# Score halves in two PSUM banks, node parts and queries in one bank each, and a new order of picks in a graph and product-key kernel

## The edit

Each head's two score halves go to two banks and the second no longer waits for the first. The steady node parts share bank 3, and the queries of two heads share bank 7; ScalarE copies the first of a pair only when both are done. Two picks of each head come ahead of the scores. In head 1 the transposes of the sums come before those of the rows, and the W3 products before the scores. The fillers go from 12 and 6 to 2 and 3.

```diff
-        steady = Work(A, MU, XN, aT, xnT3, MX, x2n, xfn, sty, mvy, lvy, banks[3], banks[2])
+        steady = Work(A, MU, XN, aT, xnT3, MX, x2n, xfn, sty, mvy, lvy, banks[3], banks[3])
...
-        q_bank = (banks[7], banks[4])
-        s_bank = banks[5:7]
+        q_bank = banks[7]
+        q_bank0 = (banks[3], banks[7])
+        s_bank = (banks[5:7], (banks[2], banks[4]))
+
+        def query_out(tq, h):
+
+            if static(tq) and tq == 0:
+                return q_bank0[h % 2][:, 0:R]
+            return q_bank[:, 128 * (h % 2):128 * (h % 2) + R]
...
-                    act.wait_ge(f_q, q + 1)
+                    act.wait_ge(f_q, q + 1 if static(tq) and tq == 0 else q + 2 - h % 2)
...
                     for h in range(HEADS):
                         if look and h == 1:
                             transposed(t + 1)
                         if node and h == 1:
-                            node_first(t + 2)
+                            node_agg(t + 2)
+                        if node and h == 4:
+                            node_h(t + 2)
+                        if look and h == 6:
+                            exps(t + 2)
+                        for j in range(h * TOPK, h * TOPK + 2):
+                            diagonal(j)
+                        if node and h == 1:
+                            node_xn(t + 2)
                         if look and 1 <= h <= 4:
                             look_up_head(t + 1, 2 * h - 2)
                             look_up_head(t + 1, 2 * h - 1)
...
                 def node_Tx(u, w=steady):
                     rows_landed(pe, u)
-                    free(pe, m_y1, u)
+                    if not static(u) or u >= 2:
+                        pe.wait_ge(m_aT, u + 1)
                     transposes(w.px, w.XN[:, 0, :]).then_inc(m_Tx, 1)
 
                 def node_T(u, w=steady):
                     pe.wait_ge(m_ag, u + 1)
-                    free(pe, m_hT, u)
+                    free(pe, m_y1, u)
                     transposes(w.pt, w.A[:, 0, :]).then_inc(m_T, 1)
...
                 def node_T2(u, w=steady):
+                    pe.wait_ge(m_x, u + 1)
                     pe.wait_ge(m_h, u + 1)
                     transposes(w.pt, w.MX).then_inc(m_T2, 1)
...
-                    need(pe, f_qs, q - 1)
+                    if static(tq) and tq == 0:
+                        need(pe, f_qs, q - 1)
+                        if h % 2 == 0:
+                            pe.wait_ge(m_y1, 1)
+                    else:
+                        pe.wait_ge(f_qs, q - h % 2)
...
                         half = slice(HALF * a, HALF * (a + 1))
-                        if a:
-                            pe.wait_ge(f_s, 2 * q + 1)
-                        pe.matmul(s_bank[h % 2][0:R, NKEYS * a:NKEYS * (a + 1)], qh[half, h % 2, 0:R],
+                        pe.matmul(s_bank[h % 2][a][0:R, 0:NKEYS], qh[half, h % 2, 0:R],
                                          keys[half, NKEYS * h:NKEYS * (h + 1)], start=True, stop=True).then_inc(f_s, 1)
...
-                keep_clock(12)
+                keep_clock(2)
...
-                keep_clock(6)
+                keep_clock(3)
...
                         if node and h == 4:
                             node_T2(t + 2)
-                        if look and 1 <= h <= 4:
-                            for part in (queries, scores):
-                                part(t + 1, 2 * h - 2)
-                                part(t + 1, 2 * h - 1)
+                        if look and 2 <= h <= 4:
+                            queries(t + 1, 2 * h - 2)
+                            queries(t + 1, 2 * h - 1)
+                        for j in range(h * TOPK, h * TOPK + 2):
+                            weighted(j)
+                        if node and h == 1:
+                            node_Tx(t + 2)
+                        if look and h == 1:
+                            queries(t + 1, 0)
+                            queries(t + 1, 1)
                         if node and h == 1:
                             node_w3x(t + 2)
                             node_w3(t + 2)
+                        if look and 1 <= h <= 4:
+                            scores(t + 1, 2 * h - 2)
+                            scores(t + 1, 2 * h - 1)
                         if node and h == 4:
                             node_w4(t + 2)
...
+                        for j in range(h * TOPK + 2, (h + 1) * TOPK):
+                            weighted(j)
```

More of the change, by code:

```diff
@@ L601, in look_up_head @@
                     q = tq * HEADS + h
-                    act.wait_ge(f_q, q + 1)
+                    act.wait_ge(f_q, q + 1 if static(tq) and tq == 0 else q + 2 - h % 2)
                     need(act, f_s, 2 * (q - 1))
-                    act.activation(qh[:, h % 2, 0:R], q_bank[h % 2][:, 0:R], ACT.Identity,
+                    act.activation(qh[:, h % 2, 0:R], query_out(tq, h), ACT.Identity,
                                    bias=bqc[:, h:h + 1]).then_inc(f_qs, 1)
@@ L608, in transposed @@
                     act.wait_ge(f_T, tq + 1)
-                    act.activation(xqT[:, :, 0:R], by_chunk(banks[4]), ACT.Copy).then_inc(f_xT, 1)
+                    act.activation(xqT[:, :, 0:R], by_chunk(q_bank), ACT.Copy).then_inc(f_xT, 1)
                 def keep_xf(tq, s, w=steady):
@@ L622, in exps @@
                     act.activation(ex[:, lo:hi], ex[:, lo:hi], ACT.Exp).then_inc(f_e, 1)
-                def node_first(u):
-                    node_xn(u)
-                    node_agg(u)
                 node_xn(0, first)
@@ L654, in tile, with diagonal @@
                     t = 2 * i + s
+                    def diagonal(j):
+                        act.wait_ge(f_in, t * PICKS + j + 1)
+                        if not static(t) or t * PICKS + j >= DSLOTS:
+                            act.wait_ge(f_pe, t * PICKS + j - DSLOTS + 1)
+                        act.activation(dg[:, j % DSLOTS, 0:R], ident[0:R, 0:R], ACT.Relu,
+                                       scale=inner[:, s, j:j + 1]).then_inc(f_dg, 1)
                     for h in range(HEADS):
@@ L671, in tile @@
                                 node_log(t + 2)
-                            if h == 4:
-                                node_h(t + 2)
                             if h in (6, 7):
                                 node_norm(t + 2, h - 6)
[L676 to L683, removed]
+                        for j in range(h * TOPK + 2, (h + 1) * TOPK):
+                            diagonal(j)
                 run_tiles(act, tile)
@@ L739, in look_up_head @@
                     for a in range(2):
-                        sc = s_bank[h % 2][0:R, NKEYS * a:NKEYS * (a + 1)]
+                        sc = s_bank[h % 2][a][0:R, 0:NKEYS]
                         dve.max(out=top[:, h, a, :], in_=sc).then_inc(f_m, 1)
                     for a in range(2):
-                        sc = s_bank[h % 2][0:R, NKEYS * a:NKEYS * (a + 1)]
+                        sc = s_bank[h % 2][a][0:R, 0:NKEYS]
                         wait_alone(dve, f_m, 2 * q + a + 1)
@@ L894, in transposed @@
                     need(pe, f_qs, tq * HEADS)
-                    transposes(banks[4], w.xf).then_inc(f_T, 1)
+                    transposes(q_bank, w.xf).then_inc(f_T, 1)
                 def queries(tq, h):
@@ L899, in queries @@
                     pe.wait_ge(f_xT, tq + 1)
-                    need(pe, f_qs, q - 1)
+                    if static(tq) and tq == 0:
[4 more added lines that the diff above has]
+                        pe.wait_ge(f_qs, q - h % 2)
                     for k in range(KC):
-                        last = pe.matmul(q_bank[h % 2][:, 0:R], wq[:, k, 128 * h:128 * (h + 1)], xqT[:, k, 0:R],
+                        last = pe.matmul(query_out(tq, h), wq[:, k, 128 * h:128 * (h + 1)], xqT[:, k, 0:R],
                                          start=(k == 0), stop=(k == KC - 1))
@@ L946, in tile, with weighted @@
                     t = 2 * i + s
+                    def weighted(j):
+                        pe.wait_ge(f_dg, t * PICKS + j + 1)
+                        if j == 0:
+                            need(pe, f_o, t - 1)
+                        pe.matmul(banks[s][0:R, :], dg[:, j % DSLOTS, 0:R], ring[j % RING][:, D:2 * D],
+                                  start=(j == 0), stop=(j == PICKS - 1)).then_inc(f_pe, 1)
                     for h in range(HEADS):
@@ L950, in tile @@
                         if node and h == 1:
-                            node_Tx(t + 2)
                             node_T(t + 2)
```

## What the kernel has to compute

```python
# node part of the first layer, after messages were summed into agg
u = mish(concat([x, agg]) @ W3 + b3)
y = x + u @ W4 + b4
y = layernorm(y) * gamma + beta            # added to the input: x2
# second layer, on xf = layernorm(x2)
q = (xf @ Wq + bq).reshape(-1, 8, 128)
s1 = q[..., :64] @ keys[:, 0].T            # 256 scores per head and half
s2 = q[..., 64:] @ keys[:, 1].T
# top 8 of each half, top 8 of the 64 sums -> 64 picks per row
inner = einsum('bd,bhkd->bhk', xf, w_down[indices])
vals = relu(inner) * softmax(scores)
out = x2 + einsum('bhk,bhkd->bd', vals, w_up[indices])
```

## The kernel as it stood

| | before |
|---|---|
| time, median of 3 | 1969.33 us (1962.94 to 1970.31) |
| profiled execution's own time | 1970.19 us |
| its span | 1966.8 us |
| mean granted TensorE clock | 0.964 |
| PE busy | 1769.2 us, 90% |
| DVE busy | 1432.6 us, 73% |
| ACT busy | 1088.9 us, 55% |
| POOL busy | 1352.8 us, 69% |

### One profiled run, no edit

The page is one execution under the profiler, slowest core; times in us unless marked ns, Lnnn a source line. Parts: engine busy times, 40 slices in busy tenths (PEclk is TensorE's granted clock), DMA queues, the critical chain, the costliest instruction groups (busy, mean ns, idle before and its releaser), DMA issues.

```text
span 1966.8 us, 26542 instructions
## 1 busy us (share of the span) xinstructions
PE 1769.2 (90%) x5230; PEld 814.0 (41%) x5230; DVE 1432.6 (73%) x3470; ACT 1088.9 (55%) x1769; POOL 1352.8 (69%) x1180
## 2 busy tenths in 40 slices
PE   7859999999999999999869998989798979898887
PEld 3324444444444444444335454535353435344321
DVE  2167888888788888887376878787778777878854
ACT  2167999999999999998213333333333333333322
POOL 2066888888888888886146577767676767676775
PEclk9979999999999999999979999999999989999899
DMA  8396888888888888887259799989898989898997
GB/s 302 124 309 126 168 168 169 168 171 170 169 168 169 169 170 172 168 168 139 43 224 372 294 396 368 398 322 405 334 390 315 399 340 382 312 400 318 391 394 311
DMA packets 175543, 515.09 MB, mean 262 GB/s; under 512 B 21871, under 2 KB 33006, under 8 KB 175312
## 3 DMA queue, kind: packets, MB, share of 16 engines
q0 software_dynamic: 144992, 473.51, 77.5%
q1 hardware_dynamic: 28032, 36.13, 5.3%
q10 hardware_dynamic: 2416, 4.46, 0.7%
HBM read 453.77 MB, written 60.23 MB: 261 GB/s over the span
## 4 chain that ended last, share of the span: by engine, by line
PE 53%; DVE 14%; issue 13%; ACT 7%; DMA 5%; POOL 2%; SPq 1%; DVEq 0%; ACTq 0%; POOLq 0%
PE bank L968 17%; PE bank L1174 15%; PE bank L859 5%; PE bank L1167 4%; ACT wide L1061 4%; PE bank L902 4%; PE bank L914 4%; DMA wide<-in_w_du,w 3%; DVE wide L1090 3%; PE bank L1151 3%; DVE wide L1129 3%; POOL wide L556 2%; DVE wide L835 2%; ACT wide L1072 1%; DMA wide<-in_ea_t 1%
## 5 line engine op out<-in xcount | busy, mean ns | idle before, releaser
L556 POOL DMA_INDIRECT wide<-in_w_du,w x620 | 656.3, 1058 | 325.3 <-issue 139.2
L968 PE MATMUL bank<-wide 128*128 128x512 f32 x1240 | 590.9, 626 | 91.3 <-ACT wide L682 87.3
L1174 PE MATMUL bank<-w,wide 128*128 128x512 f32 x1344 | 614.5, 600 | 0.0
L835 DVE SCALAR_TENSOR_TENSOR wide<-wide,w 128x512 f32<-128x512 f32 x620 | 435.8, 750 | 99.1 <-DMA wide<-in_w_du,w 89.3
L968 PEld LDWEIGHTS bank<-wide 128*128 128x128 f32 x1240 | 237.3, 199 | 432.8 <-issue 232.8
L682 ACT ACTIVATE wide<-ident,w 128x128 f32<-128x128 f32 x640 | 232.6, 398 | 318.9 <-DVE wide L835 305.9
L1174 PEld LDWEIGHTS bank<-w,wide 128*128 128x128 f32 x1344 | 242.8, 191 | 304.8 <-issue 304.6
L1032 POOL DMA_INDIRECT agg_d<-wide x168 | 287.0, 1708 | 66.0 <-issue 26.5
L1018 POOL DMA_INDIRECT wide<-P_d,wide x168 | 201.2, 1197 | 126.0 <-DVE wide L1104 75.8
L1129 DVE SCALAR_TENSOR_TENSOR wide<-wide 128x1024 f32<-128x1024 f32 (+1 forms) x172 | 206.5, 1200 | 61.9 <-ACT wide L1061 61.5
L1058 ACT ACTIVATE wide<-wide 128x1024 f32<-128x1024 f32 (+1 forms) x172 | 177.5, 1032 | 92.3 <-DVE wide L1090 85.9
(11 more groups left out here) (108 smaller groups left out, 1551.6 us busy)
## 6 DMA issues: line engine op xcount, KB each, us to landing
wide<-in_w_du,w POOLq DMA_INDIRECT x620, 6.9
agg_d<-wide POOLq DMA_DIRECT2D x22, 256.0 KB, 10.6
wide<-in_ea_t SPq DMA_DIRECT2D x84, 64.0 KB, 3.2
wide<-in_x SPq DMA_DIRECT2D x20, 256.0 KB, 6.8
wide<-agg_d SPq DMA_DIRECT2D x20, 256.0 KB, 7.8
w1a<-in_W SPq DMA_DIRECT2D x4, 1024.0 KB, 11.1
wide<-P_d,wide POOLq DMA_INDIRECT x168, 4.3
wide<-Q_d,wide POOLq DMA_INDIRECT x168, 3.8
```

The source lines that it names most:

```text
L556: pool.indirect_dma_start(out=ring[k], out_offset=None, in_=w_du, in_offset=bass.IndirectOffsetOnAxis(ap=idx[:, s, j:j + 1], axis=0), boun ...
L835: dve.scalar_tensor_tensor(junk[:, j % 2, :], ring[j % RING][:, 0:D], prob[:, s, h, k:k + 1], xc[:, s, :], ALU.mult, ALU.mult, accum_out=i ...
L968: pe.matmul(banks[s][0:R, :], dg[:, j % DSLOTS, 0:R], ring[j % RING][:, D:2 * D], start=(j == 0), stop=(j == PICKS - 1)).then_inc(f_pe, 1)
L1174: last = pe.matmul(Wb[t % 2][0:R, :], hT[:, t % 2, k, 0:R], w2[:, k, :], start=(k == 0), stop=(k == KC - 1))
```

## Forecast, written ahead of the run

TensorE was taken to bound each node tile's middle. The tiles' 10 us without overlap or 33 with it, plus about 6 ahead of tile 0, gave 1969 less 16 or 39; overlap likelier, some lost to stalls: 1938 us, range 1914 to 1960.

## On the chip

The edit saved 1.5% of the run time.

| | before | after |
|---|---|---|
| time, median | 1967.59 us (4 runs) | 1936.46 us (4 runs, 1933.40 to 1940.02) |
| ratio, 95% interval | | 0.9845 (0.9816 to 0.9874) |
| profiled execution's own time, its span | 1970.19 us, 1966.8 us | 1940.02 us, 1938.1 us |
| mean granted TensorE clock | 0.964 | 0.960 |
| PE busy | 1769.2 us | 1714.9 us |

The kernel became 1.55% faster, 31 us by the medians and 28.7 us by the two spans; the execution profiled after the change is the slowest of its four. The chain of waits of the kernel after, same tile as the earlier trace rows; columns are start us, length us, what. L864 is the transposes, L930 the scores, L870 the W3 or W4 products, L968 the weighted picks.

The account below looks back on a forecast made before the run.

Parts of the forecast that it names:

- A tile's middle is bound by TensorE, so shortening it moves the whole tile.: Node stage: TensorE works nearly without pause for 48.5 us of each tile's 96.2; whatever shortens this moves the whole tile.
- The sum had counted nine tiles: Node stage: nine of ten tiles look ahead, so the saving per tile was counted for nine, 10 or 33 us.
- Overlap leaves 1.10 us for a pair of heads and saves 4.8 a tile.: Score matmuls: neighbouring halves on different rows and banks overlap, five steps remain of eight, 1.10 us; a tile saves 4.8.
- The shared banks and the moved picks cost nothing but 1.8 us ahead of the last scores.: Tile's middle: two picks ahead of the last scores add 1.8 us; waits from shared banks were given nothing.
- The expected cure of a stall of 0.7 us at the exponent chain: Tile's middle: moved picks cover ScalarE's copies, and the stall near 1447 shrinks by some 0.7 us.
- nine tiles 33: Node stage with overlap: 3.7 us net per tile, 33 us over nine tiles that look ahead.
- Fewer fillers and shorter scores ahead of tile 0 give 6.: Ahead of tile 0: ten fewer fillers 4.3 us, three fewer 2, shorter scores 2, clock may take 2 back; about 6.
- The clock fell less than allowed for: Ahead of tile 0: a clock that falls in the gaps left by fewer fillers may take 2 us back.
- new stalls: Whole kernel: some of the overlap's gain is lost to new stalls, giving 1938 us rather than 1969 less 39.
- The feared way to a slower kernel: Node stage: without overlap, first scores behind W3 hold VectorE up, 2 us more per tile, 1981 us; slower 0.05.

## Looking back

### Why the prediction was right, and in two of its terms by luck

It said 1938 us (1914 to 1960), by 1969 less 39 with some lost to stalls; 1936.46 us was measured.

The main cause of the measured outcome is what happened to the score matmuls. With the wait between the halves of a head put back alone, the changed kernel took 1978.07 us instead of 1936.46, more than the 1968.7 us of the kernel before. The trace splits those 41.6 us. Two heads' eight score instructions take 2.30 us with the wait, 1.92 without it but all on the same rows of the array, and 1.06 without it on two sets of rows. The kernel with all scores on the same rows took 1965.61 us. So removing the wait gives about 12.5 us, and letting halves on different rows run at the same time about 29.1; by the intervals of the ratios each of these differences is uncertain by 4 to 7 us. This is what the section "Part 3: Packing small matmuls" of the Trainium skill's page "TensorE: Matmul & The Clock Gate" says of small contraction sizes: tiles on different row groups of the array run concurrently. By that page the measured speedup of four tiles of 32 rows is 3.07; here two of 64 rows give 1.92 / 1.06 = 1.8. The page "TensorEngine Tiling (Array Packing)" of the Trainium skill, in "Gotcha 1: PSUM Pressure", has the reason for the second bank: row tiles may not access the same PSUM bank simultaneously. No run here tried one bank without the wait.

Step by step:

- *A tile's middle is bound by TensorE, so shortening it moves the whole tile.* Right for tiles 0 to 7, which reach their head 1 sooner each time (16.4 us over the first seven). Wrong for the ninth: it looks ahead too, but has no node parts, and in both kernels the pick that VectorE's finish waits for is released by its gather. The chain of waits of the kernel after shows it; L563 is the gather and L846 the inner product:

```profile
1805.53 4.50 PE bank L968 x10
...
1810.23 1.00 POOL wide L563
...
1812.85 5.95 DMA b<-in_w_du,w
...
1818.82 0.76 DVE wide L846 x2
```

  The time from head 1 of that tile to its next pick after the finish is 61.5 us before and after (1798.35 to 1859.84; 1768.71 to 1830.20). Its scores got faster for nothing. The sum had counted nine tiles.
- *Overlap leaves 1.10 us for a pair of heads and saves 4.8 a tile.* The size was right, 1.06 and 5.0. The way to it was not. It read a row of 0.88 us for four instructions as 0.22 each, took that for serial speed, and thought of overlap only between neighbours in program order. With the halves grouped by rows, so that only one boundary has such neighbours, the pair still took 1.07 us and the kernel 1937.50. The row of four was itself already an overlapping pair with the latency of its end in it: two instructions alone took 0.64 to 0.70, and two more on the other rows added some 0.2. Serial instructions take 0.24 each, as the kernel with all scores on the same rows shows.
- *The shared banks and the moved picks cost nothing but 1.8 us ahead of the last scores.* This is the step that failed. The 1.72 us are there. In head 1 the transposes of sums and rows now take turns in one bank, with a copy between, and the picks put in between wait for their diagonal: from the first transposes to W3 it is 6.1 us (1393.31 to 1399.42) against 5.5 before with the scores in it (1412.65 to 1418.20). Without the picks (1.72) and the scores (2.30) that is 4.4 against 3.3, so about 1.1 us of standing still per tile. Moving head 1's two early picks back behind its scores only changed which wait it is (1935.16 us). The expected cure of a stall of 0.7 us at the exponent chain gave 0.23 (0.47 us idle before, 0.24 after). 5.0 and 0.2 less 1.7 and 1.1 leaves 2.4; measured, a tile gained 2.3 us on average and not 3.7, eight tiles 18 and not nine tiles 33. The timeline of PE shows where the rest went: over tiles 0 to 7 TensorE stood idle 60.1 us before and 80.8 after. It waits 1.03 us more in head 1, and with two picks of head 4 already done it waits about 1.8 us longer for VectorE's finish (6.34 before, 8.10 after in one tile).
- *Fewer fillers and shorter scores ahead of tile 0 give 6.* They gave 11.6. By the timelines, measured from the first filler, fillers are 6.1 of it and scores 4.2; 1.2 is an edge stage that ended earlier in that run. The clock fell less than allowed for: the first W3 products of sums took 8.02 us instead of 7.15 in the chain of waits, a loss of 0.9 and not 2.

Terms that were 15 too high and 6 too low, and a discount taken for "new stalls", met near the measured time. Putting back the wait costs 41.6 us and putting back the fillers 9.0; from 1936.5 that makes 1987, 18 above the kernel before. So the new order and the shared banks, which make the overlap possible, cost about 18 us, if the parts add; no run tried them alone. The trace agrees: with the wait back, tiles 0 to 7 take 781.9 us instead of the 765.2 of the kernel before, 16.7 more. One third of it is shown: with head 4's two early picks back behind the last scores the kernel took 1929.87 us, 6.6 less than the changed one. These picks hide ScalarE's copies, but they stand on the one stretch that the next tile waits for.

The feared way to a slower kernel, first scores late behind W3 holding VectorE up, did not come. VectorE's longest wait for scores did grow, from 4.8 to 12.9 us, but all its waits for them came to 91.0 us before and 88.3 after, and in heads 1 and 2 TensorE's pick pieces follow the scores without a gap (5.35 us for twelve instructions).

Part of the saving in a single tile's rows is clock. In both kernels one block of sixteen pick instructions runs slow, first before, then after:

```profile
1447.83 8.83 PE bank L968 x16
...
1384.49 8.82 PE bank L968 x16
```

The mean granted clock over each was 0.81, between the two levels of 1.2 and 2.4 GHz; before, it followed 35 us at 1.00 in which TensorE was busy for 34.7. At 1.00, two tiles later in the kernel before, the block took 7.13. In the kernel before, it fell between head 1 and the last scores in some tiles; after the change it never did. So the stretch from head 1 to head 4's transposes varied from 42.0 to 44.0 us before, and from 39.4 to 39.5 after.

### What to carry to other kernels

Two matmuls whose contraction is half the array can run at the same time: place them on different rows, in different PSUM banks, with no wait between. Of the 2.30 us for eight such instructions, different rows gave 0.86 and the missing wait 0.38. Before buying the banks by sharing others, price the turns that the sharing forces on each stretch; and work that hides a copy belongs where nothing downstream waits, not ahead of the last result of the critical stretch. A gain per stage holds only for the stages bound by that engine: count those with the releaser in the chain of waits.

### What the runs showed of the hardware

- The overlap of matmuls on different rows does not need them to alternate. Four instructions on one set of rows followed by four on the other took 1.07 us, as long as in alternation (1.06), while eight on one set took 1.92. How the second four get to start so early stays open. The Trainium skill's page "TensorE: Matmul & The Clock Gate" says in its Part 3 that matmuls keep program order in start and in end; with starts in order and one instruction at a time per set of rows, grouping should have left about 1.5 us, seven steps of some 0.22 (an estimate). The record's ends of matmuls are modelled, but the kernel's time (1937.50 against 1936.46 us) says the same as the rows.
- A chained wait between two such matmuls cost more than its own length in the trace. In the kernel before, the instructions at the scores' line stood idle behind each other as follows (what its engine waited for: us, times):

```profile
  PE bank L914: 37.7, 80
```

  That is 0.47 us for each of 80 heads, or 0.94 a pair, while the pair lost 1.24. How much the wait costs hangs on what could overlap: where all halves sit on the same rows, a pair without it takes 1.92 us, only 0.38 less than with it on two sets of rows.
- The pause of GpSimd between two tiles did not shrink everywhere. At one boundary it went from 10.70 us to 11.45, although the tiles were 2.3 us shorter on average; there it is VectorE's finish and the picks behind it that end it. At the boundaries before and behind, it went from 7.79 and 7.34 to 3.51 and 3.42. Over the node stage POOL's waits on the picks fell from 113.7 us (1100 to 1900) to 79.3 (1100 to 1870).
